# A two-layer transformer block: first loads reordered, the expert weights spread in three parts, no owner product, new step orders

## The chip, the cores and the metric

One Trainium2 chip, 8 cores. The same program runs on each core on 2 of the 16 batches; the cores exchange nothing. The time is device microseconds of the slowest core. Engines: PE (TensorE), DVE (VectorE), ACT (ScalarE), POOL (GpSimd) and SP (SyncE), which here only issues transfers.

## The reference, cut to what matters

Input x is 16 batches of 256 tokens by 256 channels, float32. Two layers, each of them x + attention(layernorm(x)) + ffn(layernorm(x)):

```
xn = layernorm(x)
# layer 0: attention, 16 heads of 16, causal, scale 1/16; feed-forward with weights from a 16-entry table
qkv = xn @ W_qkv.T
h = silu(xn @ lut[gate_idx].T) * (xn @ lut[up_idx].T)      # 688 hidden
x = x + softmax(mask(q k^T)) v @ W_proj.T + h @ lut[down_idx].T
xn = layernorm(x)
# layer 1: attention with rotary q and k, scale 1/4; mixture of 8 experts of 176, top 2, and a shared one of 352
p = softmax(xn @ gate_w.T); comb = top-2 of p, zero elsewhere   # tokens x 8
e_i = silu(xn @ w1[i].T) * (xn @ w2[i].T) @ w3[i].T
x = x + attention(xn) @ Wo.T + sum_i comb[:, i] * e_i + shared(xn)
```

## The kernel before, in words

**Tiling.** Rows r = 0, 1 are the core's two batches in layer 0, r = 2, 3 the same batches in layer 1. Matrix products run as fp32r, each value split in a high part (ACT rounds it) and a low part (DVE or POOL subtracts), and each product is three matmuls (`three`). So weights have steps HI (ACT) and LO (DVE or POOL). Layer 0's feed-forward has 6 hidden tiles of 128, layer 1's has 14: 3 shared (TS), then 11 of experts (TE): 8 hold the first 128 hidden rows of one expert each, and the last 3 hold the 48 rest rows of all 8 experts, in order of experts.

**Table weights (layer 0).** Indices come in four chunks. For a chunk, DVE takes the four index bits apart (BIT), ACT makes 8 tables of two values each (VALUE, L776; they need DIFF, the differences of the 16-entry table `lut`), and DVE chooses between them with COPY_PREDICATED (SELECT, L879). WHI (ACT) and WLO (POOL) split the result. LNS and LNN are the layernorm (statistics on DVE, the root on POOL, the scaling on DVE), X the transposition of xn.

**Attention.** QK, V (VR with the gate's logits) are projections. The split q and k go over SP to a stacked layout (STK: per group of two pairs six transfers of 64 KB, four groups; `stack_rows`, L502). MAX and MXM give each row's maximum, which goes through NM (a transposition, ACT's negation, SP's transfer) into the stack; ST and STM give scores, ACT the exponentials, PV the product with v. TR, OT and PROJ finish it; YA, YP and YF add to x.

**Feed-forward.** G:r:j is hidden tile j: PE's gate and up products, ACT's tanh, DVE's gating, for experts POOL's product with `combB` (L1089); H the split of the hidden tile; D the down product. The gate and hidden buffers are double, the split ones triple.

**Expert weights.** DVE computes `comb` (tokens by 8, LT), twice over, in columns 0 to 7 and 32 to 39. CT: PE transposes it, ACT copies 8 rows into `comb_raw` and all 40 into `combT`, DVE makes rows 32 to 39 the low part. KEEP stores the 8 rows to DRAM, and SPREAD loads them back to all 128 partitions in one 1 MB transfer, for the first 8 expert tiles. For the last three tiles PE makes a product with the constant owner matrix `esel` (CB: three matmuls) that gives each hidden row the weight of its expert, and ACT copies it into `combB`.

**What sets the order.** Each engine has a list of steps written out by hand (`ORDERS`), and waits inside a step only for its own inputs. SP's list is the DMA issue order. WARM steps are 8 small bf16 products each on zeros, which only keep PE busy; their results are overwritten. UNITS share two pairs of PSUM banks in turn, in PE's order. Before its list SP issues x of batch 0, the first indices, the table and the identity; then LOAD:qkv0 and LOAD:wo0, and behind these everything else that is small (`load_rest`), rope included. LOAD steps of layer 1 weights wait for the places in SBUF that layer 0 leaves: gu1_0 for the last WLO, dn1_t for G:1:t, dn1_6 for PROJ:1.

## Time and profile before

| | us |
|---|---|
| median of 3 runs | 221.61 (221.17 to 221.72) |
| the profiled execution, its time | 221.16 |
| its span, slowest core (0) | 219.2 |
| spans of all cores | 216.0 to 219.2 |
| busy on core 0: PE, DVE, ACT, POOL | 191.8, 159.5, 131.1, 95.2 |
| costliest groups: COPY_PREDICATED (SELECT) on DVE, the three G lines on PE | 38.0; 32.6, 31.6, 31.5 |
| transfers: 96 STK of 64 KB, 7 gate-up pieces of 512 KB, 8 pieces of 256 KB, 2 SPREADs of 1024 KB | median us to landing 2.4, 11.4, 5.1, 6.6 |

A row of a timeline has the start, the duration, the engine, the line of the kernel, the operation with what it writes and reads, the count of merged instructions, and in brackets how long the engine stood idle before it and what ended that. Times are counted from the span's start. PE's products overlap in the pipeline: the start of one to the start of the next is what it costs. A shared helper makes most matmuls, so PE's line numbers 565 to 567 stand for many steps, and the tile names tell them apart.

### The profile page before, as it was taken

Reading aid. Unit: us, or ns where it says so; the run is one execution under the profiler, and the core shown is the slowest. Engines: PE = TensorE matmul, PEld = TensorE weight load, DVE = VectorE, ACT = ScalarE, POOL = GpSimd, SP = SyncE. Lnnn points to the kernel's source line nnn. Section 1 sums busy time; section 2 is a strip of 40 time slices with the busy share of each in tenths; the row PEclk is TensorE's granted clock in tenths of the full one; section 3 lists DMA queues with packets and bytes.
Section 4 is the critical chain, followed back from the end, with each engine's and each line's share of the span. In section 5 each row is a group of like instructions: output and inputs, shape, how many; then the busy total and the mean of one; then the engine's idle time right before and its main releaser. Section 6 shows DMA issues by size and latency. Waiting matters only on the chain.

```text
span 219.2 us, 4589 instructions; the slowest of 8 cores (216.0 to 219.2 us)
## 1 busy us (share of the span) xinstructions
PE 191.8 (87%) x1706; PEld 164.8 (75%) x1706; DVE 159.5 (73%) x314; ACT 131.1 (60%) x224; POOL 95.2 (43%) x97
## 2 busy tenths in 40 slices
...
GB/s 107 245 217 0 67 95 104 171 4 38 106 88 62 4 0 13 252 263 320 168 21 54 91 240 142 7 3 43 103 95 56 3 2 194 2 0 3 28 20 48
DMA packets 10276, 19.05 MB, mean 87 GB/s; under 512 B 2560, under 2 KB 3984, under 8 KB 10000
## 3 DMA queue, kind: packets, MB, share of 16 engines
...
q0 software_dynamic: 80, 0.10, 0.2%
...
## 4 chain that ended last, share of the span: by engine, by line
PE 51%; DVE 18%; issue 4%; ACT 2%; SPq 2%; DMA 1%; POOL 1%; DVEq 0%
PE gu L565 5%; PE gu L566 5%; PE gu L567 5%; PE acc L565 4%; DVE values L879 4%; PE pv L681 4%; PE acc L567 3%; PE acc L566 3%; DVE mx L984 3%; PE pairb L655 3%; PE paira L655 2%; PE paira L627 2%; SPq L502 2%; DVE mx L983 2%; PE pv L684 1%
## 5 line engine op out<-in xcount | busy, mean ns | idle before, releaser
L879 DVE COPY_PREDICATED values<-bits,values 128x1024 f32<-128x1024 uint16 (+1 forms) x28 | 38.0, 1387 | 1.5 <-ACT values L776 1.0
L565 PE MATMUL gu<-xT,wG 128*128 128x256 f32 x112 | 32.6, 291 | 0.1
L566 PE MATMUL gu<-xT,wG 128*128 128x256 f32 x112 | 31.6, 282 | 0.0
L567 PE MATMUL gu<-xT,wG 128*128 128x256 f32 x112 | 31.5, 281 | 0.0
L1059 POOL TENSOR_TENSOR hs<-hb,hs 128x256 fp32r<-128x256 f32 (+1 forms) x18 | 16.2, 903 | 30.4 <-ACT hs L855 30.3
L855 ACT CAST hs<-hb 128x256 fp32r<-128x256 f32 (+1 forms) x40 | 16.1, 406 | 19.5 <-POOL hb L1089 9.5
L1089 POOL TENSOR_TENSOR hb<-hb,combB 128x256 f32<-128x256 f32 x22 | 16.5, 754 | 23.2 <-DVE hb L1022 22.3
L1027 DVE TENSOR_TENSOR hs<-hb,hs 128x256 fp32r<-128x256 f32 x22 | 11.5, 528 | 18.2 <-ACT hs L855 18.2
L1015 DVE SCALAR_TENSOR_TENSOR th<-th,gu 128x256 f32<-128x256 f32 (+1 forms) x40 | 16.5, 413 | 10.4 <-ACT th L846 10.2
L776 ACT ACTIVATE values<-bits,lut,lutd 128x1024 f32<-128x1024 uint16 x16 | 18.7, 1231 | 7.1 <-DVE bits L871 5.4
L565 PEld LDWEIGHTS gu<-xT,wG 128*128 128x128 f32 x112 | 21.1, 188 | 1.2 <-DVE hb L1022 0.6
L846 ACT ACTIVATE th<-gu 128x256 f32<-128x256 f32 (+1 forms) x40 | 15.2, 382 | 11.4 <-PE gu L567 11.3
L566 PEld LDWEIGHTS gu<-xT,wG 128*128 128x128 f32 x112 | 21.1, 188 | 0.0
L567 PEld LDWEIGHTS gu<-xT,wG 128*128 128x128 f32 x112 | 21.1, 188 | 0.0
L776 ACT ACTIVATE values<-bit0b,lut,lutd 128x1024 f32<-128x1024 uint16 (+1 forms) x16 | 20.6, 1332 | 0.0
L1053 POOL TENSOR_TENSOR wG<-rawG,wG 128x1024 fp32r<-128x1024 f32 x7 | 16.7, 2385 | 4.0 <-ACT wG L766 4.0
L1046 POOL TENSOR_TENSOR wA<-values,wA 128x1024 fp32r<-128x1024 f32 (+1 forms) x3 | 7.4, 2451 | 25.2 <-ACT wA L781 25.0
L828 ACT ACTIVATE prob<-pairb 128x768 f32<-128x768 f32 x17 | 13.8, 811 | 7.0 <-PE pairb L655 3.6
L1022 DVE SCALAR_TENSOR_TENSOR hb<-th,gu 128x256 f32<-128x256 f32 (+1 forms) x40 | 16.8, 421 | 1.4
L565 PE MATMUL acc<-wA,hs 128*128 128x256 f32 x56 | 16.8, 301 | 1.0 <-POOL hs L1059 0.4
L711 PE MATMUL paira<-ident,xn 128*128 128x128 f32 x12 | 2.8, 380 | 14.9 <-DVE xn L937 14.9
L567 PE MATMUL acc<-wA,hs 128*128 128x256 f32 x56 | 15.7, 280 | 0.0
...
## 6 DMA issues: line engine op xcount, KB each, us to landing
...
rawG<-w_lin SPq DMA_DIRECT2D x7, 512.0 KB, 11.4
...
```

Source lines behind the costliest of these rows:

```text
L565: pe.matmul(out, lhs(0), rhs(0), start=start, stop=False, **more)
L566: pe.matmul(out, lhs(0), rhs(1), start=False, stop=False, **more)
L567: return pe.matmul(out, lhs(1), rhs(0), start=False, stop=stop, **more)
L776: act.activation(value_of(r, j), bit_of(r, 0), ACT.Identity, scale=lutd[:, j:j + 1], bias=lut[:, 2 * j:2 * j + 1]).then_inc(value_done, 1)
L846: act.activation(th[rows, g % 2, :], gu[g % 2][rows, 0, :], ACT.Tanh, scale=0.5).then_inc(tanh_done, 1)
L855: act.copy(hs[rows, g % 3, 0, :], hb[rows, g % 2, :]).then_inc(h_hi, 1)
L879: dve.copy_predicated(value_of(r, kept), bit_of(r, bit), value_of(r, other)).then_inc(select_done, 1)
L1015: dve.scalar_tensor_tensor(th[rows, g % 2, :], th[rows, g % 2, :], 1.0, gu[g % 2][rows, 0, :], ALU.add, ALU.mult)\
L1022: dve.scalar_tensor_tensor(hb[rows, g % 2, :], th[rows, g % 2, :], 0.5, up_of(g, r, j), ALU.mult, ALU.mult).then_inc(hid_done, 1)
L1053: pool.tensor_tensor(piece(r, 1), raw_piece(r), piece(r, 0).bitcast(F32), ALU.subtract)\
L1059: pool.tensor_tensor(hs[rows, g % 3, 1, :], hb[rows, g % 2, :], hs[rows, g % 3, 0, :].bitcast(F32), ALU.subtract).then_inc(h_lo["pool"], 1)
L1089: pool.tensor_tensor(hb[:, g % 2, :], hb[:, g % 2, :], combB[:, j - TS, :], ALU.mult).then_inc(weighted, 1)
```

## The change: what it does

1. **First loads.** SP's fixed prologue and `load_rest` are gone; each load is a step of SP's list: XL (x of a batch), IDX (a chunk's indices), LUT, IDENT, MASKS, ROPE. The indices of chunk 0 go first, the 16-entry table second, then both batches of x, identity, qk0. ROPE and iota go behind most of the layer 1 weights. IDX:3 and LOAD:wo0 go behind the first batch's STKs.
2. **First weights in two pieces.** The 768 KB of layer 0's q, k, v weights become qk0 (512 KB) and v0 (256 KB), each with its own transfer, HI and LO. QK:0 waits only for qk0.
3. **Expert weights by three DMAs.** The 48 rest rows of each expert are dealt 16 to each of the last three tiles (`by_tile`), so all three have the same expert at the same partition. SPREAD loads experts 0 to 3, experts 4 to 7, and, for the last three tiles together, one 128 KB transfer that repeats each expert's row on 16 partitions. Each has its own semaphore, and its place in `combB` has only to be free of its own weightings of the batch before.
4. **No owner product.** CB, esel, its load, `combT`, its low part and the second copy of `comb` are gone. CT is two PE transpositions (8 rows), one ACT copy, no DVE step.
5. **ACT's table first.** ACT's first instruction is an exponential of 128 by 2 values into scratch.
6. **New orders** on all five engines; a WARM step now also waits until the PV results ahead of it are copied out.

```diff
-        LOAD:qkv0 LOAD:wo0 STK:0:0 STK:0:1 STK:0:2 STK:0:3 LOAD:qkv1 NM:0:0 NM:0:1 STK:1:0 STK:1:1 STK:1:2 STK:1:3
...
-        LOAD:wo1 LOAD:gu1_3 LOAD:dn1_5 LOAD:dn1_2 LOAD:dn1_3 LOAD:dn1_6 STK:2:0 KEEP:2 STK:2:1 SPREAD:2 STK:2:2
-        STK:2:3 LOAD:dn1_4 NM:2:0 NM:2:1 STK:3:0 STK:3:1 STK:3:2 STK:3:3 NM:3:0 KEEP:3 SPREAD:3 NM:3:1 OUT:2 OUT:3
+        IDX:0 LUT XL:0 XL:1 IDENT LOAD:qk0 IDX:1 MASKS LOAD:qkv1 LOAD:v0 IDX:2 STK:0:0 STK:0:1 STK:0:2 STK:0:3
+        LOAD:wo0 IDX:3 NM:0:0 NM:0:1 STK:1:0 STK:1:1 STK:1:2 STK:1:3 LOAD:dn1_1 LOAD:dn1_0 NM:1:0 NM:1:1 LOAD:dn1_3
+        LOAD:gu1_0 LOAD:gu1_2 LOAD:gu1_5 LOAD:gu1_1 LOAD:wo1 LOAD:dn1_2 ROPE LOAD:gu1_6 LOAD:gu1_3 LOAD:gu1_4
+        LOAD:dn1_5 LOAD:dn1_4 STK:2:0 KEEP:2 STK:2:1 SPREAD:2:0 STK:2:2 STK:2:3 NM:2:0 SPREAD:2:1 NM:2:1 STK:3:0
+        SPREAD:2:2 LOAD:dn1_6 STK:3:1 STK:3:2 NM:3:0 STK:3:3 KEEP:3 SPREAD:3:0 NM:3:1 SPREAD:3:1 SPREAD:3:2 OUT:2
...
     "pe": """
-        X:0 WARM:11 WARM:7 WARM:4 QK:0 WARM:0 X:1 WARM:3 V:0 MAX:0:0 MAX:0:1 MXM:0:0 WARM:13 WARM:5 MXM:0:1 MAX:0:2
-        MXM:0:2 MAX:0:3 WARM:10 MXM:0:3 WARM:6 MAX:0:4 G:0:0 MXM:0:4 MAX:0:5 MXM:0:5 WARM:2 MAX:0:6 MXM:0:6 MAX:0:7
-        MXM:0:7 NM:0:0 QK:1 NM:0:1 G:0:1 ST:0:0 ST:0:1 STM:0:0 STM:0:1 ST:0:2 STM:0:2 ST:0:3 STM:0:3 PV:0:0 ST:0:4
+        WARM:5 X:0 WARM:0 WARM:11 WARM:3 QK:0 X:1 V:0 WARM:4 MAX:0:0 MAX:0:1 MXM:0:0 MXM:0:1 WARM:10 MAX:0:2 MXM:0:2
+        WARM:2 MAX:0:3 MXM:0:3 G:0:0 WARM:13 MAX:0:4 MAX:0:5 MXM:0:4 WARM:7 MXM:0:5 WARM:6 MAX:0:6 MXM:0:6 MAX:0:7
+        MXM:0:7 NM:0:0 NM:0:1 QK:1 ST:0:0 STM:0:0 G:0:1 ST:0:1 STM:0:1 ST:0:2 STM:0:2 ST:0:3 STM:0:3 PV:0:0 ST:0:4
...
     "act": """
-        VALUE:0:0 VALUE:0:1 X:0 HI:qkv0 VALUE:0:2 VALUE:0:3 VALUE:0:4 VALUE:0:5 VALUE:0:6 VALUE:0:7 QK:0 VALUE:1:0
+        VALUE:0:0 VALUE:0:1 VALUE:0:2 VALUE:0:3 HI:qk0 VALUE:0:4 X:0 VALUE:0:5 VALUE:0:6 VALUE:0:7 HI:v0 QK:0
...
     "dve": """
-        LNS:0 BIT:0:0 DIFF BIT:0:1 LNN:0 BIT:0:2 BIT:0:3 SELECT:0:0 X:0 LO:qkv0 BIT:1:0 SELECT:0:1 LNS:1 SELECT:0:2
-        SELECT:0:3 SELECT:0:4 QK:0 SELECT:0:5 SELECT:0:6 LNN:1 BIT:1:1 BIT:1:2 SELECT:1:0 SELECT:1:1 SELECT:1:2 X:1
+        BIT:0:0 DIFF BIT:0:1 BIT:0:2 LNS:0 BIT:0:3 LNS:1 LNN:0 SELECT:0:0 SELECT:0:1 LO:qk0 X:0 BIT:1:0 SELECT:0:2
+        SELECT:0:3 SELECT:0:4 SELECT:0:5 QK:0 SELECT:0:6 LO:v0 BIT:1:1 LNN:1 SELECT:1:0 SELECT:1:1 X:1 BIT:1:2
...
     "pool": """
-        LNS:0 LNS:1 WLO:0 WLO:1 WLO:2 H:0:0 H:0:1 H:0:2 H:0:3 H:1:0 H:1:1 WLO:3 H:1:2 H:1:3 LO:gu1_0 H:0:4 H:0:5
-        LO:dn1_0 LNS:2 LO:gu1_1 H:1:4 LO:gu1_2 H:1:5 ESEL ROT:2 H:2:0 LNS:3 H:2:1 H:2:2 LO:dn1_1 LO:gu1_3 LO:dn1_2
+        LNS:0 LNS:1 WLO:0 WLO:1 WLO:2 H:0:0 H:0:1 H:0:2 H:0:3 H:1:0 H:1:1 WLO:3 LO:dn1_0 H:1:2 H:1:3 H:0:4 H:0:5
+        LO:gu1_0 LO:gu1_2 LNS:2 LO:gu1_5 H:1:4 H:1:5 LO:gu1_1 ROT:2 H:2:0 LNS:3 H:2:1 LO:dn1_3 H:2:2 LO:gu1_3
...
                 elif kind == "SPREAD":
-                    sp.wait_ge(comb_in_dram, 16 * (r - B + 1))
-                    sp.wait_ge(qk_lo, 1)
+                    if j == 0:
+                        sp.wait_ge(comb_in_dram, 16 * (r - B + 1))
+                        sp.wait_ge(qk_lo, 1)
+                    done = TS + NE // 2 * (j + 1) if j < 2 else NF[1]
                     if r > B:
-                        sp.wait_ge(weighted, TE * (r - B))
-                    sp.dma_start(combB[:, 0:NE, :], comb_kept[r - B].partition_broadcast(P)).then_inc(comb_spread, 16)
+                        sp.wait_ge(weighted, TE * (r - B - 1) + done - TS)
+                    if j < 2:
+                        part = slice(NE // 2 * j, NE // 2 * (j + 1))
+                        sp.dma_start(combB[:, part, :], comb_kept[r - B, part].partition_broadcast(P))\
+                            .then_inc(comb_spread[j], 16)
+                    else:
+                        sp.dma_start(combB[:, NE, :], comb_kept[r - B].unsqueeze(1).broadcast_to([NE, EPART, S]))\
+                            .then_inc(comb_spread[j], 16)
...
         def _(act):
+            act.wait_ge(neg_half_set, 1)
+            act.activation(rsum[:, :], negh[:, :], ACT.Exp)
...
-                elif kind == "CB":
-                    banks_free(pe, s)
-                    if r == B:
-                        pe.wait_ge(esel_loaded, 16)
-                    unit_read(pe, ("CT", r, None))
-                    for x, t in enumerate(range(NE, TE)):
-                        mm = pe.matmul(banks(s)[:, x // 2, (x % 2) * S:(x % 2 + 1) * S], esel(t),
-                                       combT[0:40, :], start=True, stop=True)
-                    mm.then_inc(unit_ready, 1)
...
-                    if j == TS:
-                        pool.wait_ge(comb_spread, 16 * (r - B + 1))
-                    elif j == TS + NE:
-                        unit_read(pool, ("CB", r, None))
-                    pool.tensor_tensor(hb[:, g % 2, :], hb[:, g % 2, :], combB[:, j - TS, :], ALU.mult).then_inc(weighted, 1)
+                    if (j - TS) % (NE // 2) == 0:
+                        pool.wait_ge(comb_spread[(j - TS) // (NE // 2)], 16 * (r - B + 1))
+                    pool.tensor_tensor(hb[:, g % 2, :], hb[:, g % 2, :], combB[:, min(j - TS, NE), :], ALU.mult).then_inc(weighted, 1)
```

On DVE, LO:wo0 moves from behind G:1:3 to ahead of G:0:0. On PE, CT:3 moves from behind D:2:13 and TR:2 to ahead of D:2:13.

## Rows read from the trace of the kernel before

**Rows 1.** Spans and mean granted clock of the cores; the slowest.

```profile
core 0: 219.2 us, clock 0.977
```

**Rows 2.** Busy us of engines by stretch, core 0; then PEclk, DMA share, GB/s.

```profile
0.00:15.00 15.00, 4.39 (x29) 4.05 (x29) 7.00 (x15) 7.61 (x7) 3.96 (x10) 1.00 0.69 206
15.00:44.70 29.70, 23.06 (x160) 18.89 (x161) 28.21 (x43) 24.29 (x25) 8.26 (x4) 0.83 0.42 82
44.70:82.50 37.80, 36.06 (x352) 29.11 (x352) 36.27 (x53) 31.72 (x46) 9.44 (x7) 1.00 0.26 44
82.50:215.80 133.30, 128.25 (x1166) 112.78 (x1166) 87.34 (x206) 67.43 (x149) 73.53 (x77) 1.00 0.35 87
```

**Rows 3.** Timeline of core 0: start us, us, engine, line, operation, count, idle before and releaser.

```profile
1.80 0.43 SPq L483 DMA_DIRECT2D lut<-lut_in  x1
...
8.03 0.17 DVE L864 TENSOR_TENSOR lutd<-lut 128x8 f32<-128x8 f32 x1 [2.81 <-DMA lut<-lut_in]
...
8.23 2.37 ACT L776 ACTIVATE values<-bits,lut,lutd 128x1024 f32<-128x1024 uint16 x2 [1.65 <-DVE lutd L864]
```

**Rows 4.** Timeline of core 1, ACT and DVE, to 12 us.

```profile
6.58 1.28 ACT L776 ACT_TABLE_LOAD   x1 [6.58 <-DVE bits L871]
7.88 2.38 ACT L776 ACTIVATE values<-bits,lut,lutd 128x1024 f32<-128x1024 uint16 x2
...
7.11 0.17 DVE L864 TENSOR_TENSOR lutd<-lut 128x8 f32<-128x8 f32 x1 [0.61 <-DMA lut<-lut_in]
```

**Rows 5.** Busy time from 4 to 6 us, core 0, columns as in rows 2.

```profile
4.00:6.00 2.00, 0.00 (x0) 0.00 (x0) 1.07 (x5) 0.70 (x1) 0.75 (x2) 1.00 0.43 37
```

**Rows 6.** Timeline of PE: first and last product of QK:0, of QK:1 (24 each).

```profile
14.92 0.55 PE L565 MATMUL pairb<-xT,wB 128*128 128x256 f32 x1 [1.37 <-DVE wB L887]
...
19.19 0.28 PE L567 MATMUL pairb<-xT,wB 128*128 128x256 f32 x1
...
44.70 0.39 PE L565 MATMUL pairb<-xT,wB 128*128 128x256 f32 x1 [0.33 <-DVE mx L984]
...
47.52 0.27 PE L567 MATMUL pairb<-xT,wB 128*128 128x256 f32 x1
```

**Rows 7.** SP's STK transfers of batch 0; then busy time by stretch, 20 to 30 us.

```profile
22.48 16.04 SPq L502 DMA_DIRECT2D stk<-split  x24
...
20.00:25.00 5.00, 0.04 (x1) 0.00 (x0) 4.87 (x6) 5.00 (x5) 0.64 (x1) 1.00 0.15 23
25.00:30.00 5.00, 4.31 (x23) 4.25 (x24) 5.00 (x9) 5.00 (x7) 0.00 (x0) 0.50 0.65 107
```

**Rows 8.** Timeline of DVE: LO:wo0, and QK:2's first use of rope.

```profile
86.21 1.10 DVE L887 TENSOR_TENSOR wA<-rawA,wA 128x512 fp32r<-128x512 f32 x1
...
107.23 1.22 DVE L902 TENSOR_TENSOR combB<-pairb,rope 128x1024 f32<-128x1024 f32 x1 [2.46 <-PE pairb L567]
```

**Rows 9.** Chain of waits: the owner products CB:2 and CB:3.

```profile
146.57 0.55 PE pairb L616 x3
...
179.66 0.58 PE pairb L616 x3
```

**Rows 10.** SPREAD:2, the first weighting behind it, one of G:2:11, and a stretch.

```profile
124.72 0.53 SPq L554 DMA_DIRECT2D combB<-comb_kept  x1
...
132.36 1.42 POOL L1089 TENSOR_TENSOR hb<-hb,combB 128x256 f32<-128x256 f32 x2 [0.92 <-DMA combB<-comb_kept]
...
157.40 0.73 POOL L1089 TENSOR_TENSOR hb<-hb,combB 128x256 f32<-128x256 f32 x1
...
135.00:140.00 5.00, 4.12 (x35) 3.79 (x34) 4.29 (x9) 1.33 (x3) 4.05 (x4) 1.00 0.31 73
```

**Rows 11.** POOL's split of gu1_0 and its part of LNS:2; DVE's LNN:2.

```profile
91.86 2.39 POOL L1053 TENSOR_TENSOR wG<-rawG,wG 128x1024 fp32r<-128x1024 f32 x1 [1.24 <-ACT wG L766]
...
99.05 0.22 POOL L1064 TENSOR_SCALAR vareps<-mv 128x2 f32<-128x2 f32 x1 [1.84 <-DVE mv L931]
...
100.36 0.73 DVE L937 TENSOR_SCALAR xn<-xt,mv,rstd 128x256 f32<-128x256 f32 x2
```

More of the change, by code:

```diff
@@ L47 @@
 EREST = EI - P
+EPART = P // NE
 NF = (T0, TS + TE)
@@ L80 @@
 N_GPIECE, N_DPIECE = NF[1] // 2, NF[1] // 2
-PIECES = [("qkv0", "act", "dve"), ("wo0", "act", "dve"), ("qkv1", "act", "dve"),
+PIECES = [("qk0", "act", "dve"), ("v0", "act", "dve"), ("wo0", "act", "dve"), ("qkv1", "act", "dve"),
           ("wo1", "act", "pool")] \
@@ L94 @@
 CHUNK_LO_BY = ("pool", "pool", "pool", "pool")
-UNIT_KINDS = ("X", "NM", "QK", "TR", "V", "VR", "OT", "CT", "CB", "MAX", "ST", "PROJ")
+UNIT_KINDS = ("X", "NM", "QK", "TR", "V", "VR", "OT", "CT", "MAX", "ST", "PROJ")
 LAST_READ = {other: n + 1 for n, (_, other, _) in enumerate(SELECTS)}
@@ new lines @@
+        MAX:1:2 MAX:1:3 MXM:1:2 MXM:1:3 G:0:3 G:1:0 NM:1:0 PV:0:3 MAX:1:4 MAX:1:5 MXM:1:4 MXM:1:5 D:0:0 D:0:1 G:1:1
+        V:1 D:0:2 MAX:1:6 MAX:1:7 MXM:1:6 MXM:1:7 G:1:2 ST:1:0 STM:1:0 NM:1:1 D:0:3 ST:1:1 ST:1:2 STM:1:1 STM:1:2
+        G:1:3 TR:0 ST:1:3 PV:1:0 STM:1:3 OT:0 D:1:0 PV:1:1 ST:1:4 ST:1:5 STM:1:4 STM:1:5 G:0:4 D:1:1 G:0:5 PV:1:2
+        ST:1:6 ST:1:7 STM:1:6 STM:1:7 D:1:2 D:1:3 PROJ:0 D:0:4 D:0:5 PV:1:3 TR:1 G:1:4 OT:1 G:1:5 X:2 PROJ:1 QK:2
+        G:2:0 G:2:1 D:1:4 D:1:5 WARM:8 G:2:2 VR:2 G:2:3 G:2:4 CT:2 D:2:0 G:2:5 MAX:2:0 MXM:2:0 MAX:2:1 D:2:1 X:3
@@ L154 @@
-        MAX:0:6 MAX:0:7 BIT:2:1 BIT:2:2 SELECT:2:0 SELECT:2:1 BIT:2:3 BIT:3:0 QK:1 SELECT:2:2 SELECT:2:3 SELECT:2:4
-        SELECT:2:5 SELECT:2:6 BIT:3:1 BIT:3:2 G:0:0 MAX:1:0 G:0:1 MAX:1:1 BIT:3:3 SELECT:3:0 MAX:1:2 MAX:1:3 G:0:2
-        G:0:3 MAX:1:4 MAX:1:5 SELECT:3:1 G:1:0 SELECT:3:2 MAX:1:6 SELECT:3:3 MAX:1:7 SELECT:3:4 G:1:1 SELECT:3:5
-        SELECT:3:6 TR:0 YP:0 OT:0 G:1:2 G:1:3 LO:wo0 LO:qkv1 G:0:4 G:0:5 YP:1 YA:0 YF:0 LNS:2 TR:1 LNN:2 OT:1 G:1:4
-        X:2 G:1:5 QK:2 ROT:2 G:2:0 YF:1 YA:1 G:2:1 LNS:3 ROTLO:2 LT:2 G:2:2 G:2:3 LNN:3 CT:2 X:3 MAX:2:0 G:2:4
```

187 lines of the change are left out of this document (83 added, 104 removed).

## The prediction

> **What bounds the kernel now.** I read the spans first: core 0 is the slowest at 219.2 us, at a mean granted clock of 0.977 [rows 1]. The profiled execution took 221.16 us, so 1.96 us lie outside the span; the median of the three timed runs is 221.61, 0.45 above it. The sum is made against 221.16 and the answer is given as a shift of 221.61.
>
> Then the busy times by long stretches of core 0 [rows 2]. The reader is to see three regimes. Up to 15 us nothing is full: DVE works 7.00 of 15 us. From 15 to 44.7 us DVE is full (28.21 of 29.7), while PE, 23.06 busy, runs at 0.83 of its clock and much of it is WARM products. From 44.7 us on, where QK:1 starts, PE is the bound: 36.06 of 37.8 and then 128.25 of 133.3, at clock 1.00. It has 1.74 + 5.05 = 6.8 us of idle time in 171. DVE is full too until 82.5 (36.27), half empty after it. So three things can move the end: when QK:1 starts, how much PE has to do after it, and how many of the 6.8 us of PE's gaps stay. ACT, POOL and the DMA queue count only through these.
>
> **The front: what starts QK:1.** ACT's first value table starts at 8.23 on core 0, 0.2 after DVE's DIFF, which waited 2.81 us for the 16-entry table that was issued at 1.80 behind x and the first indices [rows 3]. On core 1 it is different: the table was there at 7.11, but the ACT_TABLE_LOAD, queued behind the first BIT, ran 6.58 to 7.86, and the values start at 7.88 [rows 4]. The change attacks both: the function table is loaded at about 1 us, when POOL's first memset is done, and the value table is issued second, x third. Its landing: the 0.5 us of one issue, plus the 256 KB of x it no longer follows, about 1.2 us at the 206 GB/s of the first stretch [rows 2]; 1.7 in all, so 8.03 becomes 6.3 and the first VALUE starts at 6.5. From below: the stretch from 4 to 6 us moved 37 GB/s with the queues 43% busy [rows 5]; if that is the tiny broadcast itself, it now holds up x, x1, the identity and qk0 by the same time, and the landing may gain only the 0.5.
>
> Before X:0 ACT now has five VALUEs and HI:qk0 instead of two VALUEs. At 1.19 per 1024 columns [rows 3], with HI:qk0 counted the same and 0.6 each for the two 512-column halves of X, QK:0 can start at V + 6 × 1.19 + 1.2 = V + 8.3, where V is the first VALUE. Before it was V + 6.7 (14.92 less 8.23) [rows 3, 6]. With V = 6.5 that is 14.8: QK:0 starts when it did. But QK:0 itself took from 14.92 to 19.47 because PE had idled before it, against 44.70 to 47.80 for the same 24 products in QK:1 [rows 6]: 1.45 us more. In the new order WARM:0, 11 and 3 (24 products) stand between X:0 and QK:0, and X:0 comes later, so the hole ahead of QK:0 closes. I take the end of QK:0 as 1.5 us earlier; with V = 8.1 (only 0.5 gained) and no clock gain it is 1.4 later, with V = 5.9 and full clock 2.2 earlier.
>
> What hangs on the end of QK:0 is the queue of SP: 24 STK transfers from 22.48 to 38.52, one each 0.67 us [rows 7], which feed MAX:0:0 to MAX:0:7 and so NM:0 and QK:1. It moves as a block. DVE, the other chain there, has the same work ahead of MAX:0:7 (LO:qk0 and LO:v0 for LO:qkv0) and gains the same 1.5: it starts its SELECTs earlier and does SELECT:0:5 before QK:0. **Front: -1.5 us (-2.2 to +1.4).** On v0: it lands before its HI is due, eight VALUEs later, and IDX:3 and wo0, issued behind the STKs at 38 us, are due 10 us after.
>
> The Trainium skill ("ScalarE: Activation LUTs", What ACT_TABLE_LOAD costs) gives 1.28 us for the load and 1.38 us of drain behind it, 2.66 in all. By it, hiding the load would be worth up to 1.4 us more on core 1, and the front -2.9. The trace agrees with the 1.28 and not with the drain: on core 1 the first VALUE follows the end of the load within 0.02 us [rows 4].
>
> **LO:wo0 ahead of TR:0.** It took 1.10 us of DVE at 86.21, in a stretch that is loose [rows 8]. Now it lies in the stretch to 82.5, where DVE is full [rows 2]; PE is full there as well, so it costs between 0 and 1.1. I take **+0.3**, since each later DVE step has PE work queued beside it.
>
> **No owner product.** CB:2 and CB:3 are three PE products each; the chain of waits passes through both, 0.55 and 0.58 us [rows 9]. Both lie in the PE-bound stretch: **-1.1 us** (-0.7 to -1.1; 0.7 if only their slots of 0.12 us go). With them go four ACT copies, two DVE subtractions, four small DVE products and POOL's ESEL transfer. ACT and DVE are half empty there, so these are worth nothing in the sum beyond gaps.
>
> **Three SPREADs for one.** SPREAD:2 was issued at 124.72 and landed at 132.36; POOL waited for it, then ACT and DVE for POOL, and from 135 to 140 PE is busy only 4.12 us [rows 10]. That is 1 MB in 7.6 us. The first piece is 512 KB and opens G:2:3 to G:2:6. Taking half of the 7.6 us as growing with the bytes, an estimate, half the bytes save 1.9 us. KEEP and the STK:2:1 before it keep their places, so this shortens the chain itself. Of this PE can get back the 0.88 us that it lost from 135 to 140, and hardly more: **-0.9 us** (-2.0 to 0). Behind which work do the other pieces stand? SPREAD:2:1 waits behind NM:2:0 and is issued near 136, due at G:2:7 after 142. SPREAD:2:2 waits behind STK:3:0, and is issued near 154; its weighting ran at 157.40 [rows 10], so it may be a microsecond late, but D:2:11 is some 6 us of PE work later. LOAD:dn1_6 goes behind it and is due near 163. In the last batch all three follow KEEP:3 at once and wait only for weightings of batch 2 that are over.
>
> **POOL's queue.** In the new order POOL splits gu1_0, and then gu1_2, before LNS:2. A split takes 2.39 us [rows 11]. LNS:2's rstd was ready to start at 99.05, and DVE's LNN:2 ran at 100.36 [rows 11]. With two splits back to back after H:0:5, LNS:2 starts about 1.3 us late relative to the rest; X:2 and all of batch 0's second layer follow, with G:1:5 and PROJ:1 as cover. **+0.4 us** (0 to +1.6). ROPE's load now stands behind eleven weight pieces, about 98 us against a need at 107.23 [rows 8]: nothing, while the load of gu1_0 starts near 86.
>
> **The rest of the new orders.** NM:0:1 ahead of QK:1 sends its transfer earlier; G:0:1 goes behind ST:0:0; TR:2, TR:3 move among D and G. With 6.8 us of gaps in all, they can give at most some 3 and can open others: 0 (-3 to +2).
>
> **Sum.** -1.5 + 0.3 - 1.1 - 0.9 + 0.4 + 0 = -2.8 us. 221.16 becomes 218.4 for a profiled execution, 221.6 becomes **218.8 us** for the median.
>
> **Rivals.**
> (a) The orders close PE's gaps. For it: the gaps are many small waits, the largest after SPREAD:2, and a reordered PE queue is what closes them. Against: some can't be closed by PE's order. With 3 of the 6.8 us returned besides: 215.8.
> (b) The front gives nothing: the value table lands no sooner, because its slow 64-byte pieces and not x were what it waited for, and then QK:0 starts at V + 8.3 = 16.4 instead of 14.9. The front term is then between 0 and +1.4, +1.0 in place of -1.5; the DMA share from 4 to 6 us [rows 5] speaks for it, core 1 against it. 221.6 - 2.8 + 2.5 = 221.3, no change to speak of.
> (c) Slower: PE's clock falls where PE is the bound. PE idled from 20 to 25 us and then ran at 0.50 from 25 to 30 [rows 7]. That cost nothing since DVE was the bound. In the new order QK:0 ends earlier, the hole after it up to X:1 is longer, and the 16 WARM products ahead of MXM:0:1 are gone from there. If the half clock lasts ten us beyond QK:1's start, PE loses half of ten, 5 us: 218.8 + 5 = 223.8. It decides when the granted clock after the start of QK:1 is below 1. Against it: the clock was back at 1.00 for all of the stretch from 44.7 on [rows 2], and 40 WARM products still stand between MAX:0:1 and MXM:0:5.
> (d) The small terms end at their far bounds: 0.8 more for LO:wo0, 1.2 more for POOL's queue, no 0.9 from SPREAD, and 1 for the new orders: 218.8 + 3.9 = 222.7. POOL's idle time between its splits speaks against it.
>
> **How the numbers follow.** Forecast (217.4 to 220.2) 0.48, (a) 0.24, (b) 0.13, (c) 0.08, (d) 0.07. The bounds of the named terms run from -5.3 to +3.4, that of the new orders aside; the range 215.4 to 221.6 leaves (c), most of (d) and the edge of (a) out. A measurement can tell 0.3%, 0.66 us, from no change. Faster by more: all of the forecast, (a) and a fifth of (b), less the ends: 0.75; within: 0.10; slower: 0.15.
>
> **What would show it.** DIFF by 6.6 us and the first VALUE at once after it; QK:0's products at full rate, ended by 18; the last STK:0 issued by 37; QK:1 started near 43.2; clock 1.00 from there; combB's first piece landed within 6 us of its issue and PE without a gap over 0.5 us behind QK:3; LNN:2 released by POOL's rstd. Wrong it would be if the busy time of PE from QK:1 to the end hardly fell, if QK:1 started no sooner, or if the gaps in the last 130 us sum to more than 5 us.

## The result and the profile after

The changed kernel takes 219.84 us (median of 13 runs, 218.17 to 221.06) against 221.44 for the kernel before, run beside it: ratio 0.9926, with a 95% interval of 0.9901 to 0.9951. That is 1.6 us less. The forecast was 2.8 less, so the gain is real and little over half as large. The profiled execution took 219.9 us; the slowest span fell from 219.2 [rows 1] to 218.0. In some executions, of several versions, the cores of one die run at a lower granted clock and the time is 227 us or more; the ratios leave these out.

The cores after the change, from the view of spans:

```profile
core 3: 218.0 us, clock 0.974
...
core 6: 213.0 us, clock 0.984
```

There is now 5.0 us between the slowest and the fastest core. The time is that of the slowest, so below I give means over the 8 cores of a profiled execution, and say where single cores differ. Three marks are read off the timeline of each core: the start of ACT's read of QK:1, the start of DVE's shuffle, which follows its product with rope behind QK:2 (called QK:2 below), and the end.

| mean over 8 cores, us | before | after | difference | forecast |
|---|---|---|---|---|
| start to ACT's read of QK:1 | 46.75 | 48.52 | +1.8 | -1.5 |
| from there to QK:2 | 60.65 | 60.02 | -0.6 | +0.7 |
| from QK:2 to the end | 110.51 | 107.45 | -3.1 | -2.0 |
| span | 217.91 | 216.00 | -1.9 | -2.8 |

So the sum came near by errors of opposite sign: the front lost where it was to gain, and the second layer gained more. The marks are those of one execution each, and these two were both on the long side: the mean of the spans is 217.9 in the profiled execution of the kernel before and 216.5 to 217.5 (217.0 on the mean) in the 37 others whose cores are on record; after the change it is 216.0 against 214.3 to 216.3 (215.3) over all 13. Differences below 1 us between marks of two executions are to be taken with that.

Busy time by stretch on core 3 (length, then PE, PEld, DVE, ACT, POOL, then the granted clock, the DMA share, GB/s; to be held against [rows 2]):

```profile
15.00:44.70 29.70, 19.38 (x160) 15.68 (x158) 28.57 (x41) 22.24 (x22) 5.57 (x2) 0.89 0.45 84
44.70:50.00 5.30, 3.75 (x18) 3.75 (x19) 3.90 (x5) 4.52 (x7) 0.00 (x0) 0.68 0.02 6
50.00:55.00 5.00, 4.67 (x40) 3.43 (x38) 3.04 (x3) 4.02 (x6) 0.00 (x0) 1.00 0.00 0
```

Before 44.7 us it looks as it did: DVE is full. The new thing is the second row: right where QK:1 runs and PE ought to be the bound, PE is idle for 1.55 of 5.30 us and its granted clock is 0.68.

**Where the front went.** Timeline of core 3 (start, length, engine, line, operation; in brackets the idle time before it and what ended it), first the two waits that the change attacked:

```profile
0.79 1.28 ACT L756 ACT_TABLE_LOAD   x1 [0.79 <-PEq L1139]
1.26 0.41 SPq L512 DMA_DIRECT2D lut<-lut_in  x1
...
6.04 0.17 DVE L852 TENSOR_TENSOR lutd<-lut 128x8 f32<-128x8 f32 x1 [1.78 <-DMA lut<-lut_in]
...
6.24 3.50 ACT L771 ACTIVATE values<-bits,lut,lutd 128x1024 f32<-128x1024 uint16 x3 [3.96 <-DVE lutd L852]
```

DIFF ends by 6.2 us and VALUE starts at once; against core 0 in [rows 3] both are 2 us earlier, but core 3 itself had DIFF at 6.36 and VALUE at 6.62 in the kernel before. Then what follows QK:0, from the same timeline:

```profile
18.83 1.01 ACT L781 CAST split<-pairb 128x1024 fp32r<-128x1024 f32 x1
...
16.08 5.20 DVE L867 COPY_PREDICATED values<-bits,values 128x1024 f32<-128x1024 uint16 x4
21.17 1.21 DVE L879 TENSOR_TENSOR split<-pairb,split 128x1024 fp32r<-128x1024 f32 x1
...
22.48 2.04 SPq L483 DMA_DIRECT2D stk<-split  x3
```

ACT gives its part of QK:0 by 19.84, but DVE is at four SELECTs in a row until 21.2. The first STK goes out at 22.48, the very time of [rows 7]. As means: the first VALUE 7.59 to 5.86 (1.7 earlier), ACT's read of QK:0 19.64 to 18.86 (0.8 earlier), DVE's 21.00 to 20.82, the first STK 22.32 to 22.12. Of 1.7 us, 0.2 is left.

**Where it then lost.** Timeline of core 3 from the end of the STKs to QK:1:

```profile
38.92 0.57 SPq L506 DMA_DIRECT2D rawA<-w_lin  x1
...
44.18 0.62 ACT L761 CAST wA<-rawA 128x512 fp32r<-128x512 f32 x1 [3.18 <-DMA rawA<-w_lin]
44.70 1.24 ACT L771 ACTIVATE values<-bits,lut,lutd 128x1024 f32<-128x1024 uint16 x1
45.84 0.36 ACT L809 ACTIVATE nmT<-paira 8x256 fp32r<-8x256 f32 x1
...
46.25 0.57 PE L566 MATMUL paira<-xT,wB 128*128 128x256 f32 x1 [1.86 <-ACT nmT L809]
46.62 0.41 PE L567 MATMUL paira<-xT,wB 128*128 128x256 f32 x1
46.84 0.41 PE L568 MATMUL paira<-xT,wB 128*128 128x256 f32 x1
```

The first row is LOAD:wo0, issued only when the 24 STKs are out. It lands 5.3 us later. ACT's order has HI:wo0 ahead of NM:0:0, so ACT waits 3.18 us for weights that no product uses for some 50 us (PROJ:0's first product starts at 96.3), and behind it stand a VALUE and NM:0:0, whose bank QK:1 takes. PE stands still meanwhile, its clock falls, and QK:1's first 15 products start 0.21 us apart instead of 0.12: that is the 1.2 GHz level. The clock dipped below 1 from 45 to 50 us on cores 3, 4 and 5; it is these that read QK:1 at 50.9, 48.6 and 50.0.

The 1.8 us of the front can be taken apart by the timelines of DVE and PE, as means over the 8 cores. DVE's last maximum (MAX:0:7) ended 0.5 us sooner (43.6 to 43.1). But QK:1's first product, which stood 0.06 us behind it, now stands 1.75 us behind it: 0.6 of this is NM:0:1, which the new order puts ahead of QK:1 (without the late wait, in the first experiment, it is 0.63), and the rest is ACT's wait. And QK:1 took 3.55 instead of 3.09 us from its first product to the end of its last, which is the clock. As NM:0:1's products now lie ahead of the mark, the stretch behind it is shorter by about the same 0.5 to 0.6 us; the -0.6 of the table's second row is that, and no gain.

**The second layer.** The first weighting behind SPREAD:2:0 and the largest gap behind it, core 0, against [rows 10]:

```profile
124.72 0.54 SPq L551 DMA_DIRECT2D combB<-comb_kept  x1
...
131.10 1.44 POOL L1067 TENSOR_TENSOR hb<-hb,combB 128x256 f32<-128x256 f32 x2 [3.27 <-DMA combB<-comb_kept]
...
137.00 0.36 PE L566 MATMUL acc<-wA,hs 128*128 128x256 f32 x1 [0.94 <-POOL wA L1033]
```

On this core the piece is there 1.3 us sooner. Over the 8 cores the time from the issue to POOL's first use fell from 7.3 us (6.7 to 8.6) to 5.1 (4.1 to 6.6): 2.2, near the 1.9 of the estimate. The queue part of the page says the same of the transfers alone (count, size, median us), in the kernel before and in the changed one:

```profile
combB<-comb_kept SPq DMA_DIRECT2D x2, 1024.0 KB, 6.6
```

```profile
combB<-comb_kept SPq DMA_DIRECT2D x4, 512.0 KB, 4.1
```

### The profile page after: what moved, and what is told of

Its sections match the earlier page's. It is cut to its first block, busy times and chain, and to the rows that moved or that the text cites. A ratio compares the mean times of both kernels' runs of the same rounds, so it can differ in the third digit from the quotient of the medians.

```text
span 218.0 us, 4572 instructions; the slowest of 8 cores (213.0 to 218.0 us)
## 1 busy us (share of the span) xinstructions
PE 187.7 (86%) x1700; PEld 162.3 (74%) x1700; DVE 157.4 (72%) x309; ACT 129.9 (60%) x222; POOL 94.2 (43%) x96
## 4 chain that ended last, share of the span: by engine, by line
PE 52%; DVE 14%; SPq 14%; DMA 8%; issue 6%; ACT 5%; DVEq 0%; ACTq 0%
SPq L483 12%; PE gu L566 6%; PE gu L567 5%; PE gu L568 5%; DMA rawB<-w_lin 4%; PE acc L566 4%; DVE values L867 4%; PE pv L673 4%; PE acc L567 3%; PE acc L568 3%; DMA rawA<-w_lin 2%; PE paira L647 2%; PE pairb L647 2%; ACT values L771 2%; PE paira L566 2%
## 5 line engine op out<-in xcount | busy, mean ns | idle before, releaser
L867 DVE COPY_PREDICATED values<-bits,values 128x1024 f32<-128x1024 uint16 (+1 forms) x28 | 38.8, 1409 | 1.4 <-ACT values L771 0.6
L1039 POOL TENSOR_TENSOR hs<-hb,hs 128x256 fp32r<-128x256 f32 (+1 forms) x18 | 17.5, 975 | 29.1 <-ACT hs L843 29.1
L1010 DVE TENSOR_TENSOR hs<-hb,hs 128x256 fp32r<-128x256 f32 x22 | 10.0, 459 | 10.0 <-ACT hs L843 10.0
```

What stands on the lines that cost most here:

```text
L867: dve.copy_predicated(value_of(r, kept), bit_of(r, bit), value_of(r, other)).then_inc(select_done, 1)
L1039: pool.tensor_tensor(hs[rows, g % 3, 1, :], hb[rows, g % 2, :], hs[rows, g % 3, 0, :].bitcast(F32), ALU.subtract).then_inc(h_lo["pool"], 1)
```

## The experiments

Each was timed in several rounds beside the kernel before. Ratios are to that kernel; a bracket behind a ratio is its 95% interval.

### One word moved: LOAD:wo0 ahead of the STKs

```diff
-        ... LOAD:v0 IDX:2 STK:0:0 STK:0:1 STK:0:2 STK:0:3 LOAD:wo0 IDX:3 NM:0:0
+        ... LOAD:v0 IDX:2 LOAD:wo0 STK:0:0 STK:0:1 STK:0:2 STK:0:3 IDX:3 NM:0:0
```

> The changed kernel with LOAD:wo0 issued before STK:0:0 instead of behind the 24 STK transfers. Theory T1 (the late transfer holds ACT): in the changed kernel ACT stands 3.2 us at HI:wo0 (core 3, 40.99 to 44.18) for a transfer issued at 38.9, and NM:0:0, NM:0:1 and so QK:1 wait behind it in ACT's order; the wait goes, QK:1 ends 1.5 to 2.5 us earlier than the changed kernel's mean of 48.5 us, and the time falls by 1.5 to 2.5 us, to about 217.9. Rival T2 (QK:1 is late because NM:0:1 now stands ahead of it on PE and takes its bank pair): the wait moves from HI:wo0 to nothing useful, QK:1 stays after 47.5, time within 0.5 us of the changed kernel. Rival T3 (PE's clock): the fall to about 0.66 between 45 and 50 us on three cores is the cause; if it stays there with wo0 early, T3.

Measured: 216.24 us, ratio 0.9803 [0.9784, 0.9823], 2.7 us better than the changed kernel by the ratios. QK:1 is read at 46.34 on the mean (48.52 in the changed kernel), and the clock is 1.00 on every core from 35 us on. Core 4, timeline of ACT and the stretch of QK:1:

```profile
40.80 0.61 ACT L760 CAST wA<-rawA 128x512 fp32r<-128x512 f32 x1
...
43.36 0.37 ACT L808 ACTIVATE nmT<-paira 8x256 fp32r<-8x256 f32 x1 [0.80 <-PE paira L635]
...
44.70:50.00 5.30, 5.11 (x45) 4.61 (x43) 5.30 (x7) 5.28 (x6) 0.00 (x0) 1.00 0.03 6
```

HI:wo0 waits for nothing, nmT waits for PE as it should, and PE is busy for 5.11 of 5.30 us. The late load was the loss, and this version beats both kernels. Of the rivals, the clock (T3) falls, since it is back at 1.00 with the load moved; the place of NM:0:1 (T2) is not the main cause, but it costs the 0.6 us ahead of QK:1 that stay in this version.

### The transfer late, but its reader later

```diff
-        WHI:1 HI:wo0 VALUE:2:4 NM:0:0 NM:0:1 VALUE:2:5 G:0:0 VALUE:2:6 QK:1 ST:0:0
+        WHI:1 VALUE:2:4 NM:0:0 NM:0:1 VALUE:2:5 G:0:0 VALUE:2:6 QK:1 HI:wo0 ST:0:0
```

> The changed kernel with its sync queue as it is (the output weights' transfer behind the STKs), but ScalarE's conversion HI:wo0 moved from ahead of VALUE:2:4 to behind its read of QK:1. The changed kernel gave 219.8 us (0.993), the version with the transfer ahead of the STKs 216.2 (0.980). Theory (what the late transfer cost is ScalarE's 3.2 us wait at HI:wo0, ahead of the split of NM:0:0 on which QK:1 rests, and the fall of TensorE's clock behind it): NM:0:0 split at 42.0 to 42.8 instead of 44.4, QK:1's read at 46.0 to 46.8 instead of 48.5, the clock 1.00 from 45 us on on every core, and 216.0 to 217.0 us, ratio 0.979 to 0.984. Rival (the late transfer itself holds up something else, the STKs' landing or the loads behind it): QK:1 not before 47.5 and 218.5 us or more.

Measured: 216.33 us, ratio 0.9786 [0.9752, 0.9820]; NM:0:0 at 42.42, QK:1 read at 46.44, clock 1.00 from 35 us on on every core. SP's queue is here that of the changed kernel. So the cost is not in the transfer; it is in ACT's wait, ahead of NM:0:0.

### QK:1 ahead of NM:0:1

```diff
-        MXM:0:7 NM:0:0 NM:0:1 QK:1 ST:0:0
+        MXM:0:7 NM:0:0 QK:1 NM:0:1 ST:0:0
```

> The changed kernel with one step moved on PE: NM:0:1 behind QK:1, as in the kernel before. T1 (wo0 late) says QK:1 no longer waits for ACT's NM:0:0, as it now takes the bank pair that MAX:0:7 left, so it starts near 43.5 and ends near 46.5; but ACT's later steps and NM:0:1 still stand behind HI:wo0, and the transfer of NM:0:0 that opens ST:0:0 is as late as before: time 0.5 to 1.5 us below the changed kernel. T2 (the place of NM:0:1 is the whole cause): 1.8 us or more below it, about 218.0. If neither QK:1 nor the time moves, both are wrong.

Measured: 225.88 us, ratio 1.0212 [1.0178, 1.0247]; no theory had a slower kernel. The engines' other queues had been left in their order. Core 0, timeline of PE and busy time by stretch:

```profile
51.25 0.80 PE L646 MATMUL pairb<-stk 49*128 49x256 f32 x4 [5.29 <-DVE split L878]
...
55.00:60.00 5.00, 5.00 (x35) 2.50 (x34) 4.76 (x6) 2.82 (x4) 0.00 (x0) 0.50 0.29 46
60.00:65.00 5.00, 5.00 (x42) 2.57 (x36) 1.65 (x5) 3.20 (x5) 0.22 (x1) 0.50 0.62 103
```

QK:1 ended at 45.4, but ACT read its bank at 48.9, behind NM:0:1, VALUEs and G. ST:0:0 wants that bank, and PE was idle for 5.29 us. After it the clock stayed at 0.50 (1.2 GHz) past 65 us on this core, and PE is busy for 5.00 of 5.00 us in both rows. All eight cores have the same wait of 5.3 us; on six of them the clock was back at 0.82 or more between 55 and 60 us. The mean from QK:1 to QK:2 grew from 60.0 to 64.9. This is the mechanism of rival (c), produced by an idle time of 5 us ahead of PE-bound work.

### The mechanisms in the old orders, and the table alone

The first has the new code (loads in the new pieces, three SPREADs, no owner product) with the step orders of the kernel before, without ACT's early exponential; its three SPREADs stand one behind the other. The second is the kernel before with nothing but that exponential:

```diff
+            act.wait_ge(neg_half_set, 1)
+            act.activation(rsum[:, :], negh[:, :], ACT.Exp)
             for kind, r, j in ORDER["act"]:
```

> The code of the changed kernel (no owner product, expert weights by three DMAs issued one behind the other at the old place, first weights in two pieces) with the orders of the kernel before, its order of first loads included, and without ACT's first exponential. It tells the mechanisms of layer 1 from the orders. The prediction's terms give -1.1 for the owner product and -0.9 for the first SPREAD: 2.0 us below the kernel before, about 219.4, with QK:1 ended at 46.6 as before and the stretch from QK:2 to the end, 110.5 us before and 107.4 in the changed kernel, at about 108.5. Rival: the 3 us of that stretch come from the new orders, then it stays above 109.5 and the time is within 1 us of before.

> The kernel before with ACT's first exponential alone, so that the function table is loaded at 0.8 us. Where the 16-entry table is there before the load is done (cores 1 to 3 in the profile before), the first VALUE starts up to 1.3 us earlier, on core 0 not at all. Theory F1 (a head start at VALUE:0:0 goes through to the end): the mean over cores of the first VALUE falls by 0.7 us and the time by 0.3 to 0.8 us. Rival F2 (it is lost before QK:0, for the first weights land at 11.4 and ACT waits for them): QK:0 ends when it did and the time is within 0.3 us of before.

Measured: 222.49 us, ratio 1.0073 [1.0049, 1.0098], for the old orders, and 221.32, ratio 1.0027 [1.0005, 1.0049], for the table alone. The old orders were expected at about 219.4, and their rival, that the second layer's gain comes with the new orders, is right. Both read QK:1 at 45.9. The mean from QK:2 to the end is 111.4 in the first, 0.9 more than before, although the owner product is gone. Where it went, core 4, timeline of PE and a stretch:

```profile
134.77 0.51 PE L617 MATMUL pairb<-stk 48*128 48x256 f32 x4 [2.51 <-DMA stk<-split]
...
135.00:140.00 5.00, 5.00 (x32) 4.85 (x31) 3.84 (x7) 0.62 (x1) 1.28 (x1) 0.66 0.19 57
```

PE waits 2.51 us for an STK:2 transfer that was issued behind the three SPREADs (0.99 us there in the kernel before), and then works at 0.66 of its clock. So the pieces of the change are worth nothing, or less, without a place for each in SP's queue.

### One SPREAD again, in the new orders

```diff
-        ... STK:2:1 SPREAD:2:0 STK:2:2 STK:2:3 NM:2:0 SPREAD:2:1 NM:2:1
+        ... STK:2:1 SPREAD:2:0 STK:2:2 STK:2:3 NM:2:0 NM:2:1          # SPREAD:2:0 = all 8 rows
```

The same in row 3. This and all that follow start from the version with LOAD:wo0 ahead of the STKs (216.24).

> The version with LOAD:wo0 ahead of the first STK (216.2 us, ratio 0.980), but the rows of the 8 experts come again in one transfer of 1 MB where SPREAD:2:0 and SPREAD:3:0 stand, and only the third piece stays apart. Theory (the first piece of 512 KB landed only 1.3 us sooner than the whole had, 131.1 against 132.4, and what POOL does sooner reaches the matmul engine at a fraction): 216.3 to 216.9 us, ratio 0.981 to 0.984; the one transfer lands near 132, and the time from QK:2 to the end grows by 0.1 to 0.7 us from 106.9. Rival (the split was worth the 0.9 us of the prediction or more): 217.1 us or later. Second rival (a transfer less in SP's queue frees the STK transfers behind it): 216.0 us or less.

Measured: 218.10 us, ratio 0.9909 [0.9883, 0.9935]: 2.3 us slower, as the rival said. The landing is back at 7.0 us on the mean. But the price is not the weighting, which the prediction followed. Core 5, timeline of PE:

```profile
133.11 0.50 PE L617 MATMUL pairb<-stk 48*128 48x256 f32 x4 [1.57 <-DMA stk<-split]
```

PE waits for STK:2:2, which is queued behind 1 MB (issued at 123.2, used by POOL at 131.1 on this core). This wait is 1.57 to 2.15 us on cores 1, 3, 5 and 6, and from QK:2 to the end these take 108.6 to 109.0; the other four wait 0.4 or less and take 107.2 to 107.5. Without the edit all eight wait for nothing there and take 106.6 to 107.4. The mean of the spans grew by 0.8 us only, the slowest by 1.5. The Trainium skill ("DMA: Bandwidth & Descriptors", Queues, rings and completion order) says that the transfers issued by SP share one ring on each transfer engine, which takes its descriptors in order. The trace agrees: on core 5 the STK transfer lands at 133.1, behind the spread's 131.1.

### The three SPREADs one behind the other, in the new orders

```diff
-        STK:2:1 SPREAD:2:0 STK:2:2 STK:2:3 NM:2:0 SPREAD:2:1 NM:2:1 STK:3:0 SPREAD:2:2
+        STK:2:1 SPREAD:2:0 SPREAD:2:1 SPREAD:2:2 STK:2:2 STK:2:3 NM:2:0 NM:2:1 STK:3:0
```

> The version with the output weights' transfer ahead of the first STK (216.2 us, 0.980), but the three transfers SPREAD:2:0 to SPREAD:2:2 one right behind the other, ahead of STK:2:2; SPREAD:3 as it was. One transfer of 1 MB instead of the two halves cost 2.3 us in these orders (0.991 against 0.980), while in the old orders, where the three stood one behind the other, the split brought nothing. Theory (what the split is worth hangs on what stands between its halves: two halves in a row fill the transfer engines as one whole does, and STK:2:2, STK:2:3 and the reads of ST:2 wait): the gap of TensorE in front of the ST:2 products grows to 1.5 to 2.5 us, the first half still lands near 126.4 (4.4 to 5.5 after its issue), and 217.2 to 218.2 us, ratio 0.985 to 0.990. Rival (only the first half's sooner landing counts, for POOL's hid factors): 216.0 to 216.6 us.

Measured: 220.99 us, ratio 0.9990 [0.9959, 1.0021]: 4.1 us slower than its base by the ratios, far more than the theory's 1 to 2. Core 0, timeline of SP and PE, and a stretch:

```profile
123.01 1.00 SPq L549 DMA_DIRECT2D combB<-comb_kept  x2
124.06 0.67 SPq L552 DMA_DIRECT2D combB<-comb_kept  x1
...
135.47 0.80 PE L617 MATMUL pairb<-stk 48*128 48x256 f32 x4 [4.12 <-DMA stk<-split]
...
135.00:140.00 5.00, 4.53 (x22) 4.28 (x23) 3.16 (x5) 0.00 (x0) 1.38 (x2) 0.50 0.02 7
```

and the same stretch of core 2, where the wait was 1.29 us:

```profile
135.00:140.00 5.00, 4.50 (x41) 3.87 (x40) 4.94 (x11) 2.16 (x6) 1.89 (x2) 1.00 0.00 0
```

PE is as busy in both stretches (4.53, 4.50), but at half the clock it starts 22 instructions instead of 41. Cores 0 and 7 (waits of 4.12 and 4.07, clock 0.50) need 112.3 and 112.7 us from QK:2 to the end, cores 2 and 6 (1.29 and 1.76, clock 1.00) 107.7 and 107.8. The first half landed as soon as in the base, 5.0 us after its issue, so the rival falls: the time went elsewhere. What the landing is worth by itself shows on the four cores of the experiment above that hardly waited for STK:2: landed at 6.3 instead of 5.1 us, they took 107.4 from QK:2 to the end against 106.9, so 0.5 us at most. The expectation took the wait into account and left out the clock. The Trainium skill ("TensorE: Matmul & The Clock Gate", HAM oscillation) describes this: a wait for a transfer lets the gate close, and the work behind it starts cold. The two rows above agree.

### The front's other parts

**Without ACT's first exponential** (its two lines dropped).

> The version with LOAD:wo0 ahead of the first STK (216.2 us), without ACT's first exponential, so the table is loaded in front of the first VALUE, after the difference of the table is there. The load lasts 1.28 us and the difference is there at 5.65. Theory (what the front gains before the first VALUE is lost again before the first STK: with 1.7 us gained only 0.2 came through): first VALUE near 7.1 instead of 6.1, QK:0's read later by 0.1 to 0.3, the first STK at 21.7 to 22.0, and 216.3 to 216.8 us, ratio 0.981 to 0.983. Rival (VALUE's first start goes through to the end whole): 217.2 us or later.

Measured: 216.18 us, ratio 0.9812 [0.9789, 0.9835]. The first VALUE is no later (5.99 against 6.11). Core 1, timeline of ACT:

```profile
4.04 1.28 ACT L768 ACT_TABLE_LOAD   x1 [4.04 <-DVE bits L856]
5.56 4.64 ACT L768 ACTIVATE values<-bits,lut,lutd 128x1024 f32<-128x1024 uint16 x4 [0.24 <-DVE lutd L849]
```

The load waits only for the first BIT, runs while the value table is still on its way, and ends 0.24 us ahead of it. With the indices first in the queue, an early table load has nothing to hide.

**x first again** (`XL:0 IDX:0 LUT` for `IDX:0 LUT XL:0`).

> The version with LOAD:wo0 ahead of the first STK (216.2 us), but batch 0's activations are again the first transfer, ahead of the indices and of the value table. Theory (QK:0 is bound by its weights' halves and x's halves, and the chain to the first STK by VALUE and SELECT only loosely): DIFF ends 1.0 to 2.0 us later than 5.65, the first VALUE at 7.0 to 8.0, but ACT's read of QK:0 moves by less than 0.3 from 18.3 and the first STK by less than 0.3 from 21.65: 216.0 to 216.6 us, ratio 0.979 to 0.982. Rival (the value table's place in the queue is what the front gained): the first STK at 22.3 or later and 217.0 us or more.

Measured: 216.10 us, ratio 0.9803 [0.9782, 0.9823]. DIFF came 0.75 us later (less than expected), ACT's read of QK:0 0.2 later, the first STK 0.25 later, the end where it was. The value table's place is worth nothing that can be measured.

**DVE's read of QK:0 ahead of SELECT:0:5.**

> The version with LOAD:wo0 ahead of the first STK (216.2 us), with VectorE's reads of QK:0 ahead of SELECT:0:5. In the changed kernel VectorE came to QK:0 1.4 us after ScalarE had given its split, because SELECT:0:4 and SELECT:0:5 stood in front of it. Theory (that queue is where the front's gain was lost): VectorE reads QK:0 0.5 to 1.5 us sooner (20.3 before), the first STK is issued at 20.3 to 21.2 instead of 21.65, NM:0:0 up to 1.0 sooner, and 215.2 to 215.9 us, ratio 0.976 to 0.978. Rival (the stacked transfers end with the last SELECT or with the maxima, not with their first issue): the first STK sooner, but MAX:0:0 and NM:0:0 within 0.3 of before, and 216.0 to 216.6 us.

Measured: 216.90 us, ratio 0.9837 [0.9815, 0.9859]. The first STK goes out 0.6 us sooner (21.07), but MAX:0:0 comes 0.9 later (31.51 against 30.61). Core 0, timeline of DVE:

```profile
18.83 1.23 DVE L878 TENSOR_TENSOR split<-pairb,split 128x1024 fp32r<-128x1024 f32 x1 [0.58 <-ACT split L780]
```

DVE now comes to QK:0 before ACT has given its part, and waits. DVE has all of its work up to the maxima still to do, so what it waits there it does not get back. The rival is right that the first STK does not count; it did not see that DVE's own idle time does.

### Two small terms of the second layer

**Six products put back where the owner products stood** (256 columns each, two groups of three).

> The version with the output weights' transfer ahead of the first STK (216.2 us, 0.980), with two added steps of three TensorE products each, of 256 columns in bf16 into a part of the value bank that nothing reads: one ahead of NM:2:1, one behind MXM:3:7, in the stretch in which TensorE has work. The owner product that the change dropped stood twice in this stretch, at 0.55 and 0.58 us. No output is touched. Theory (TensorE bounds this stretch, its gaps over 0.35 us from 104 us on sum to 3 us, so work added there counts whole): 1.1 us for six products if they cost what the owner product cost, 0.7 if a bf16 product costs the time of its columns alone: 216.9 to 217.4 us, ratio 0.983 to 0.986. Rival (the gaps take them in, so that the removed product was worth nothing): 216.0 to 216.5 us. Below 216.0 is expected by neither.

Measured: 216.97 us, ratio 0.9832 [0.9787, 0.9876]; from QK:2 to the end 107.52 against 106.92 on the mean, so +0.6. One of the groups, core 1, timeline of PE:

```profile
142.77 0.50 PE L577 MATMUL pv<-maskb,identb 128*128 128x256 bf16 x3
```

By the timed ratios alone 0.6 and nothing can't be told apart, since the intervals overlap; the marks in the trace say 0.6, which is six slots of 0.10 us, and not the 0.50 that a group's row shows. PE's busy time from QK:2 on says the same, 101.67 against 101.11 us on the mean. These stand-ins are bf16; of the owner products themselves only the removal was measured, with everything else.

**LNS:2 ahead of POOL's second split.**

> The version with the output weights' transfer ahead of the first STK (216.2 us, 0.980), with POOL's small step LNS:2 ahead of the split LO:gu1_2, as the old order had one split ahead of it. In this version rstd is at 96.8 on core 0, behind two splits of 2.36 us each. The prediction charged 0.4 us for the second split. Theory (the term is real: LNN:2, X:2 and QK:2 follow rstd): rstd 2.0 to 2.4 us sooner, QK:2 0.3 to 1.5 us sooner, and 215.2 to 216.0 us, ratio 0.975 to 0.979. Rival (what follows is bound by TensorE's queue ahead of X:2, and the split that is now later delays G:2:0 and what is behind it): QK:2 within 0.2 us of before and 216.0 to 216.8 us.

Measured: 217.1 to 217.3 us, ratio 0.9837 [0.9784, 0.9889], so at best no gain. QK:2 came 0.8 us later on the mean (107.15 against 106.35). Core 0, timeline of POOL and DVE:

```profile
92.64 2.39 POOL L1032 TENSOR_TENSOR wG<-rawG,wG 128x1024 fp32r<-128x1024 f32 x1 [0.22 <-ACT wG L760]
96.98 0.22 POOL L1043 TENSOR_SCALAR vareps<-mv 128x2 f32<-128x2 f32 x1 [1.94 <-DVE mv L918]
97.96 2.39 POOL L1032 TENSOR_TENSOR wG<-rawG,wG 128x1024 fp32r<-128x1024 f32 x1
98.29 2.53 DVE L924 TENSOR_SCALAR xn<-xt,mv,rstd 128x256 f32<-128x256 f32 x2
```

POOL stands idle for 1.94 us, since DVE's statistics are not there sooner. The two splits had nearly fitted in front of them: in the version with both ahead, core 0 has the statistics at 95.9 and POOL begins its step at 96.5. What then costs is in the last two rows. The second split now runs on POOL while DVE scales xn (LNN:2), and the scaling takes 2.53 us, to the end of the split, where it takes 0.74 with POOL idle; it is 2.4 to 2.5 on all eight cores, and PE waits 1.02 us for xn on core 0. So POOL's split holds DVE up, and the longer scaling covers the 0.8 us of QK:2.

## Why the prediction was right and where it was wrong

**The bound and the method: right; the nearness of the sum: luck.** From QK:1 on the end moved with PE's work, gaps and clock; in front of it DVE was the bound, and what ACT and PE gained there disappeared. That 219.84 lies 1.0 us from the forecast is owed to errors that cancelled: the front came out 3.3 us worse than forecast and the second layer 1.1 better. By the prediction's own sign ("if QK:1 started no sooner") the front failed: QK:1's first product went from 43.6 to 44.9 us.

**The front, -1.5: wrong, it was +1.8.** Two steps failed.
- *"The end of QK:0 as 1.5 us earlier", and all of it through to QK:1.* The first half came in part: QK:0's 24 products now ran faster (3.3 us from the first start to the last, 4.4 before) but began 0.6 later, and ACT read them 0.8 sooner. But the step let DVE gain "the same 1.5" because its work up to MAX:0:7 is the same. DVE has no slack there, and its queue reached QK:0 only 0.2 us sooner. In the versions of the new orders without the late wait QK:1 was read at 46.0 to 46.8 us, against 46.75 before. But the old orders, and the kernel before with the table load alone, read it at 45.9 in executions of the usual length, and the 46.75 comes from one that was 0.9 us longer than usual. So no gain of the front is shown, even without the late wait.
- *"IDX:3 and wo0, issued behind the STKs at 38 us, are due 10 us after."* This is the step that cost most. ACT came to HI:wo0 at 41 us, 2.1 after the issue, and waited 3.18. I had priced the moved load by the queue that it joins and by its last consumer, and not looked up which ACT step reads it first and what is queued behind that step. Worth: 2.7 us by the first experiment and 3.1 by the second.

**LO:wo0, +0.3, and POOL's queue, +0.4.** Together with the new orders of that stretch they gave about nothing, since the -0.6 of the table is NM:0:1, now ahead of the mark. POOL's term is shown to be empty or nearly so: with one split ahead of LNS:2, POOL waits for DVE, and with two it comes 0.5 us behind it. The prediction's own row had this ([rows 11]: vareps there waited 1.84 us for mv), and I read it as a place in POOL's queue. LO:wo0 was not tried by itself.

**No owner product, -1.1: oversized.** The stand-ins showed 0.6. The chain's rows of 0.55 and 0.58 count from the first product's start to the last one's end, and neighbours overlap that. The lower bound, slots, was the right price.

**SPREAD, -0.9: its landing right (2.2 us sooner against 1.9), its path wrong, its size too small.** The weighting behind the first piece gives 0.5 us at most: with all three pieces in a row the first lands as early, and the kernel is 4.1 us slower. The gain comes from what is no longer ahead of STK:2:2. In the changed kernel that wait was at most 0.2 us on any core, before it was 0.45 to 1.46 on four; a single SPREAD in the new orders costs 2.3 us.

**The new orders, 0: undersized; the second layer's gain hangs on them.** From QK:2 to the end the changed kernel won 3.1 us, and the same mechanisms in the old orders lost 0.9. The busy time of PE by stretch, read from QK:2 to its last product on each core, tells where:

| mean over 8 cores, us | PE busy | PE idle |
|---|---|---|
| before | 103.4 | 3.6 |
| changed kernel | 101.3 | 2.7 |
| new code in the old orders | 102.6 | 5.2 |
| changed kernel, LOAD:wo0 moved | 101.1 | 2.4 |

So of the 3.1 us only 0.9 are closed gaps. The other 2.1 are busy time, of which the six dropped products explain 0.6; the remaining 1.5 are the same products in less time, which comes with the new order of steps. Which steps do this was not measured. So rival (a) named a mechanism that was at work (the orders) but put it wholly into the gaps, and the late load hid it from the time: with that load moved the ratio of 0.9803 is 217.2 on the forecast's scale, just below the forecast's range (217.4 to 220.2), on (a)'s side.

**Rival (c)** described its mechanism rightly and in the wrong place. The clock did fall where PE should have been the bound, on three cores. It was not the missing WARM products, but a wait of ACT. The changed kernel paid part of it; the experiment with QK:1 moved paid it in full, with 4.9 us more between QK:1 and QK:2, of which the rest of the wait itself is about half. **Rival (b)**, the front gives nothing, came out for another reason than its own: the value table did land sooner, and it did not matter. **(d)** did not come.
